# Making dt and dt*x on GpSimd in front of its first gating of a chunk

**Trace summary.** How to read it: one execution, slowest core, us unless ns; L and a number is a source line. 1 busy time by engine, 2 the same in 40 slices (tenths; PEclk the granted TensorE clock), 3 DMA queues, 4 the chain that set the end, 5 groups by cost and what they waited for, 6 DMA issues and landing times. The chain is left out here.

```text
span 636.3 us, 7667 instructions
## 1 busy us (share of the span) xinstructions
PE 490.6 (77%) x1760; PEld 167.2 (26%) x1760; DVE 573.0 (90%) x1076; ACT 398.1 (63%) x580; POOL 433.1 (68%) x373
## 2 busy tenths in 40 slices
PE   3917567688889888888778987788787798686795
PEld 2402121222323232332223232222223232222232
DVE  6439999999999999999999999999999999999621
ACT  2554745486766848595767758485857758474253
POOL 4208577777867686887868686878868686776731
PEclk9966987689998978889999889889899988898899
DMA  1357272736345270736355270726354361711001
GB/s 52 71 162 135 99 143 91 134 100 130 104 93 158 35 198 18 158 92 133 118 94 155 45 204 8 173 69 134 115 108 142 60 173 12 179 43 33 16 18 33
DMA packets 37798, 64.24 MB, mean 101 GB/s; under 512 B 2569, under 2 KB 27154, under 8 KB 35730
## 3 DMA queue, kind: packets, MB, share of 16 engines
q1 hardware_dynamic: 37778, 64.02, 43.1%
HBM read 25.73 MB, written 4.72 MB: 48 GB/s over the span
## 5 line engine op out<-in xcount | busy, mean ns | idle before, releaser
L463 POOL TENSOR_TENSOR gated<-state,C_rep 128x1024 f32<-128x1024 f32 x128 | 300.5, 2361 | 61.6 <-DVE state L716 61.2
L716 DVE TENSOR_TENSOR_SCAN state<-decay,driven 128x512 f32<-128x512 f32 x256 | 301.4, 1205 | 0.3 <-issue 0.3
L509 ACT ACTIVATE decay<-rep,neg_a 128x510 f32<-128x510 f32 x256 | 174.7, 713 | 41.6 <-DVE state L716 33.1
L708 DVE TENSOR_TENSOR driven<-B_ps,rep 128x512 f32<-128x512 f32 x256 | 163.4, 684 | 13.1 <-DMA rep<-drive_in 13.1
L876 PE MATMUL B_ps<-u,w_B 128*128 128x512 f32 x128 | 83.6, 741 | 34.8 <-DVE driven L708 34.8
L885 PE MATMUL y_ps<-gated,gather 128*32 128x512 f32 x512 | 78.9, 691 | 34.8 <-POOL gated L463 34.8
L401 POOL TENSOR_TENSOR rstd_f<-mom_f,minus_half 128x4 f32<-128x4 f32 x16 | 16.1, 1009 | 109.0 <-DVE mom_f L735 109.0
L936 PE MATMUL side<-zzT,w1g 128*128 128x512 f32 x128 | 70.1, 657 | 13.2 <-DVE mom_t L783 6.1
L956 PE MATMUL side<-hid,w2c 128*128 128x512 f32 x128 | 64.5, 629 | 0.0
L558 ACT ACTIVATE hid<-side,bias 128x512 f32<-128x512 f32 x64 | 41.4, 686 | 25.8 <-PE side L936 25.7
L916 PE MATMUL side<-zT,diag_conv 128*128 128x512 f32 x96 | 49.7, 638 | 1.4 <-ACT zT L541 1.4
(11 more groups left out here) (123 smaller groups left out, 594.6 us busy)
## 6 DMA issues: line engine op xcount, KB each, us to landing
rep<-drive_in SPq DMA_DIRECT2D x64, 512.0 KB, 8.5
C_rep<-c_dram SPq DMA_DIRECT2D x16, 1024.0 KB, 5.6
xf<-x SPq DMA_DIRECT2D x16, 256.0 KB, 5.6
xb<-x SPq DMA_DIRECT2D x16, 256.0 KB, 5.6
out<-ob SPq DMA_DIRECT2D x16, 256.0 KB, 5.7
consts<-cols SPq DMA_DIRECT2D x1, 512.0 KB
c_dram<-c_rows SPq DMA_DIRECT2D x16, 32.0 KB, 6.5
bias_rows<-bias_parts SPq DMA_DIRECT2D x3, 0.0 KB, 1.7
```

What stands on the lines that cost most here:

```text
L463: g.tensor_tensor(gated[:, pair // 2, 2 * (pair % 2):2 * (pair % 2) + 2, :], state[:, pair % 4, :, :], C_rep[:, q, pair // 2, :].unsqueeze ...
L509: a.activation(starts(decay[:, k % DECAYS]), starts(rep[:, m.base % 2, k % GROUPS, 0]), ACT.Exp, scale=neg_a[:, k:k + 1]).then_inc(s_decay, 1)
L708: v.tensor_tensor(driven[drive_bank(k)][:, :], B_ps[n % 2][:, :], rep[:, m.base % 2, k % GROUPS, 1], ALU.mult).then_inc(s_driven, 1)
L716: v.tensor_tensor_scan(state[:, (k // 2) % 4, k % 2], decay[:, k % DECAYS], driven[drive_bank(k)][:, :], 0.0, ALU.mult, ALU.add).then_inc( ...
```

**Old kernel.**

- median of 3 runs: 636.75 us (635.61 to 637.09)
- profiled execution: 638.09 us, its span 636.3 us
- VectorE (DVE) busy: 573.0 us, 90% of the span
- ScalarE (ACT) busy: 398.1 us, 63%
- GpSimd (POOL) busy: 433.1 us, 68%
- TensorE (PE) busy: 490.6 us, 77%
- mean granted TensorE clock: 0.899 of full speed
- GpSimd idle in front of the front norm's rstd (L401): 109.0 us in 16 waits, for VectorE's mom_f
- VectorE idle in front of the residual add (L767): 10.6 us in 9 waits, for TensorE's transposes

**Computes.**

```python
xp = jnp.pad(x, ((0, 0), (1, 1), (0, 0)))
u = silu(xp[:, :-2] * conv_w[0] + xp[:, 1:-1] * conv_w[1] + xp[:, 2:] * conv_w[2])
Bcoeff, Ccoeff = jnp.split(u @ W_bc + b_bc, 2, axis=-1)
dt = softplus((u @ W_dt + b_dt) @ W_dtp + b_dtp)
# a scan over the sequence, for each feature d and each of 16 states n:
#   h = exp(A[d, n] * dt) * h + B[n] * x * dt
#   y = sum over n of C[n] * h
return y + x * Dcoeff
```

**Change tried.** VectorE no longer makes dt and dt*x. GpSimd makes them, with the same two operations and the same waits, after the rstd and the shift of the front norm and before its first gating. On VectorE they stood after the scan of block 1 (in the two opening stages, at the place of block 2).

```diff
-DVE_AT = dict(norm_stats=0, dt_parts=1, residual=8, tail_stats=9, result=15)
+DVE_AT = dict(norm_stats=0, residual=8, tail_stats=9, result=15)
...
-DVE_START = dict(DVE_AT, dt_parts=2)
...
 @@ GpSimd's step
+                def dt_parts():
+                    if h_c.i is not None or h_c.base > 0:
+                        wait(pool, s_rep[1 - h_c.base % 2], (h_c + -1).halves(16 * GROUPS, 16 * GROUPS))
+                    wait(pool, s_ln, h_c.times(1, 1))
+                    wait(pool, s_zt, h_c.times(1, 1))
+                    g.tensor_tensor(drive_in[:, 0], relu_pre[:, :], ln_pre[:, :], ALU.add).then_inc(s_dt, 1)
+                    wait(pool, s_dt, h_c.times(1, 1))
+                    g.tensor_tensor(drive_in[:, 1].rearrange("p (b t) -> p b t", b=NB),
+                                    drive_in[:, 0].rearrange("p (b t) -> p b t", b=NB),
+                                    zT[:, h_c.base % 2, :, 1:SEQ + 1], ALU.mult).then_inc(s_dtx, 1)
...
                 at = POOL_AT
+                if live(s, COEF):
+                    dt_parts()
                 for pair in range(PAIRS):
...
 @@ VectorE's step
-                def dt_parts():
-                    (the same two operations on v, with the same waits)
...
-                at = slots(s, DVE_START, DVE_AT, DVE_END)
+                at = slots(s, DVE_AT, DVE_AT, DVE_END)
...
-                    if k == at["dt_parts"] and live(s, COEF):
-                        dt_parts()
```

**Forecast.** VectorE, busy 90% of the span, was taken to bound the steady stages, with a GpSimd-TensorE chain to its residual add growing where tight. 636.75 + 11 + 1.2 - 1.4 gave about 648 us, range 639 to 656.

**After the run.** Slower: a run takes 1.8% more time than it did.

The kernel with the change took 647.89 us (median of 4 runs, 646.54 to 649.56), against 636.33 us before (median of 4, the three of the table and a further one). The ratio is 1.0183, with a 95% interval of 1.0148 to 1.0217: slower by 11.6 us, clear of the noise; whether the loss is above 2% the interval leaves open. The forecast was 648 us, in a range of 639 to 656.

What follows compares the result with a forecast made beforehand.

Steps and rivals of the forecast that it cites:

- Two operations off VectorE are worth 1.4 us a stage: In each steady stage, VectorE loses two operations of 0.69 and 0.83 us; that alone would be 1.4 us a stage.
- Two operations on GpSimd cost 2.55 to 2.6 us in the chain: Between GpSimd's first rstd and first gating, two 128x512 tensor_tensors of 1.27 us lengthen the chain by 2.6 us with the semaphore.
- The chain runs from the rstd over z and TensorE's transposes to VectorE's residual add: From the rstd at 325.82 through gatings, z and TensorE's transposes to the add at 337.73: no slack, growth 1.2 us net.
- In the stages where the add did not wait there was 1.0 us of slack, so the loss is 0.2 us there and 0.8 us in the mean: y transposes ended at 300.53, the residual add began at 301.56; VectorE waited there in 9 of 16 calls, hence 0.8 us mean.
- 14 stages at 0.8 us, 11 us: Over the 14 stages that still make z, a mean loss of 0.8 us each adds 11 us.
- The opening costs 1.2 us, the stage that makes dt but no z gains 1.4 us: First dt*x, ahead of the first scan, comes 1.2 us later; the stage making dt but no z gains 1.4 us.
- The sum of 648 us: Whole kernel: 636.75 + 11 + 1.2 - 1.4, about 648 us; slower was given 0.84.
- The strongest way to the other side, 616 us, if slack were large: Slack over 2.6 us in most stages keeps VectorE's 1.4 us over 15 stages, near 616 us; faster was given 0.12.
- The later landing of rep has room: The later load of rep has most of a stage to land; no cost was put on it.

**Why the prediction was right in its sum and wrong in some of its steps.**

The main cause of the 11.6 us: in every stage GpSimd's order, from its rstd of the front norm to the end of its gating of pairs 2 and 3, is part of a closed chain with VectorE's work, and the change lengthened GpSimd's part of the chain by 2.4 us while it shortened VectorE's part by 1.3 to 1.4 us. A stage went from 35.26 to 36.26 us. The same two operations ahead of the rstd, where GpSimd idled for mom_f (the moments of the front norm, which VectorE makes), gave 617.43 us; behind it they gave 647.89 us.

Timeline of the kernel before: first a stage in which VectorE's residual add did not wait, then one in which it did.

```profile
290.34 1.01 POOL L401 TENSOR_TENSOR rstd_f<-mom_f,minus_half 128x4 f32<-128x4 f32 x1 [5.51 <-DVE mom_f L735]
...
299.25 4.68 POOL L463 TENSOR_TENSOR gated<-state,C_rep 128x1024 f32<-128x1024 f32 x2
...
325.82 1.01 POOL L401 TENSOR_TENSOR rstd_f<-mom_f,minus_half 128x4 f32<-128x4 f32 x1 [5.60 <-DVE mom_f L735]
...
334.73 4.67 POOL L463 TENSOR_TENSOR gated<-state,C_rep 128x1024 f32<-128x1024 f32 x2
...
361.30 1.01 POOL L401 TENSOR_TENSOR rstd_f<-mom_f,minus_half 128x4 f32<-128x4 f32 x1 [5.51 <-DVE mom_f L735]
```

From the rstd to the end of that gating it is 13.6 us in both, from there to the next rstd 21.9 us in both. The kernel after has 16.0 us and 20.6 us:

```profile
293.19 1.01 POOL L400 TENSOR_TENSOR rstd_f<-mom_f,minus_half 128x4 f32<-128x4 f32 x1 [4.17 <-DVE mom_f L747]
...
304.48 4.68 POOL L475 TENSOR_TENSOR gated<-state,C_rep 128x1024 f32<-128x1024 f32 x2
...
329.72 1.01 POOL L400 TENSOR_TENSOR rstd_f<-mom_f,minus_half 128x4 f32<-128x4 f32 x1 [4.27 <-DVE mom_f L747]
```

The same two stretches in each kernel, as means over the last seven stages that run from one such rstd to the next:

| kernel | rstd to end of gating, us | end of gating to next rstd, us |
|---|---|---|
| before | 13.6 | 21.9 |
| after | 16.0 | 20.6 |
| two spare operations on GpSimd, dt left on VectorE | 15.9 | 22.0 |
| VectorE's two operations cut to 8 columns | 13.6 | 20.8 |
| dt on GpSimd, ahead of the rstd | 13.6 | 20.5 |

Each stretch answers to its own part of the change alone.

- *Two operations off VectorE are worth 1.4 us a stage.* Right. With them cut to 8 columns on VectorE and nothing added to GpSimd the kernel took 620.36 us, 1.23 us a stage less. With them made on GpSimd ahead of the rstd it was 1.40 us a stage.
- *Two operations on GpSimd cost 2.55 to 2.6 us in the chain.* Nearly right: 1.27 and 1.18 us in the trace. As spare work in the kernel before they cost 2.30 us a stage in the mean, and the kernel took 670.54 us.
- *The chain runs from the rstd over z and TensorE's transposes to VectorE's residual add.* Right as far as it goes: the idle time at the add grew from 10.6 to 39.2 us.
- *In the stages where the add did not wait there was 1.0 us of slack, so the loss is 0.2 us there and 0.8 us in the mean.* This step failed. Nothing was free: the chain has a second end. VectorE's next tensor_tensor, a 128x4 step of mom_b with both inputs in SBUF, cannot start while GpSimd gates pairs 2 and 3. Its row showed it already in the kernel before: 0.79 to 0.89 us in place of 0.17 us in the four steady stages without a wait at the add. Stages with and without that wait were equally long (in the kernel before, from 254.95 us on, seven rstds of GpSimd in a row came 35.4 to 35.5 us after the last one), and in the kernel after the last seven were 36.5 to 36.6 us, one of them 37.1. So the loss was 1.0 us in the mean and did not depend on the wait at the add. With the transposes of y moved ahead the wait at the add went, that step grew to 2.9 us, and the kernel still took 645.15 us. With that step moved behind more of VectorE's work as well it took 632.69 us.
- *14 stages at 0.8 us, 11 us.* Between the first residual add and the thirteenth the trace has twelve stages at 1.0 us, 12.0 us: the count too high and the loss a stage too low nearly cancel, which is luck.
- *The opening costs 1.2 us, the stage that makes dt but no z gains 1.4 us.* Up to the first residual add the opening cost 0.8 us. The end gained 4.3 us, and this term was mis-sized most. In the last stage that makes dt, which has no front norm, VectorE's dt*x ran into GpSimd's gating of pair 0 and took 2.72 us instead of 0.69. The change removed that stall of 2.0 us along with the 1.4 us of work, and this stage became 3.4 us shorter (35.43 to 32.04 us from add to add). The other 0.9 us came in the two stages behind it; its cause stays open. The timeline of the kernel before has the stall of dt*x:

```profile
534.63 2.71 POOL L463 TENSOR_TENSOR gated<-state,C_rep 128x1024 f32<-128x1024 f32 x1 [1.58 <-DVE state L716]
...
535.17 2.72 DVE L759 TENSOR_TENSOR drive_in<-drive_in,zT 128x512 f32<-128x512 f32 x1
```

- *The sum of 648 us.* That it met the median of 647.89 us is partly luck. The three parts as the traces have them (0.8 + 12.0 - 4.3) make 8.5 us; the other 3.1 us is how far the two profiled executions lay from their medians.
- *The strongest way to the other side, 616 us, if slack were large.* It did not come with the change as made. The same work ahead of the rstd reached about this time, 617.43 us, in another way: GpSimd's wait for mom_f took it up.
- *The later landing of rep has room.* Right: VectorE waited for rep (the replicated dt and dt*x) only once in the whole run, 13.9 us at the first scan against 13.1 us before.

**What to carry to other kernels.**

Moving work to a less busy engine helps only where that engine truly idles: not by its busy share, but ahead of a wait of that engine that would end as late anyway and so takes the work up. Here moving the two operations across one rstd was worth 30 us. And before a gap in front of a waiting instruction is called slack, look at the durations of the next few instructions: a 128x4 tensor_tensor of 0.8 us, where others of its shape take 0.17 us, is a wait in disguise, and GpSimd's row that ends at the same moment names what it waits for.

**What the runs showed of the hardware.**

A VectorE operation whose two inputs are both in SBUF and a GpSimd gating held each other up for whole instructions, without a semaphore between them. With the transposes of y early, an operation of 0.17 us lasted up to 3.0 us. In eleven stages of that run it waited for the rest of one gating and the whole of the next: once it was ready at 305.00, the next gating started at 305.50, and it ended at 307.88 with that one. The lock may have fallen on GpSimd as well: in the kernel before the gating at 534.63 lasted 2.71 us in place of 2.35, and VectorE's add of relu and log was running when it started. With that add cut to 8 columns the gating there took 2.34 us; this is one case only. VectorE's scans (`driven` in PSUM) ran at 1.20 us beside the gatings.

The fp32 add of 128x512 took 1.274 us on GpSimd and 0.686 us on VectorE, a ratio of 1.86; the multiply took 1.18 and 0.69 us.

TensorE's clock was low after the longer gap that the change made in this stage. Stretches of the kernel after: length, busy us of each engine, granted clock, DMA share, GB/s.

```profile
296.90:301.60 4.70, 0.14 (x1) 0.00 (x0) 4.70 (x6) 0.72 (x1) 4.70 (x4) 0.71 0.70 99
301.60:303.60 2.00, 1.97 (x9) 0.31 (x10) 2.00 (x4) 0.00 (x0) 2.00 (x5) 0.50 0.98 188
```

TensorE idled 4.58 us for GpSimd's gating. The granted clock was then 0.50 (1.2 GHz), and the eight matmuls that sum quad 0 (the first four blocks) took 1.94 us. In a stage of the kernel before, after an idle time of 2.74 us, they took 1.07 us at a granted clock of 1.00 (2.4 GHz):

```profile
331.87:333.00 1.13, 1.07 (x8) 0.16 (x8) 1.13 (x3) 0.00 (x0) 1.13 (x3) 1.00 0.82 243
```

The length of the gap alone does not tell: elsewhere in the kernel before these matmuls took 1.94 us after 2.40 us idle, and in the kernel after 1.07 us after 3.39 us. z was ready at 303.30 and its transposes began at 303.50, so the low clock added about 0.2 us on the way to the residual add in that stage. It was the end of the gating that VectorE met last there.
